# w7 streamed by single units in six buffers, four more label slots laid over early-stage tiles, and one half tile's x reload moved behind the turned rows

## What was changed

w7 is loaded by single units (up to 600 KB, 4800 B to a partition) into six buffers, where it was two units in three. The label ring gets four more slots, 17 in all; they lie in a new region, stage, which also holds tiles that only the earlier stages use (poolT, flat, hflat, wts, w5sb). The slots that are new to the ring late on are filled three steps apart from each other. The x loads that reuse the second half tile's slots are issued from step 0 on, four steps apart, behind the first reads of the turned rows, where they were issued ahead of them at step -13. The last chunk but one of the labels goes to VectorE and ScalarE together (kind V, where it was D), and SyncE stores the last two tiles' scores instead of GpSimd.

```diff
-    LSLOTS = 13
+    LSLOTS = 17
-    WSLOTS = 3
-    WUNITS = 2
-    NWB = (NU + WUNITS - 1) // WUNITS
+    WSLOTS = 6
     AHEAD = 2
-    WCOLS = WUNITS * QUAD * E
+    WCOLS = QUAD * E
...
-    KIND = ["PDPDV"[(n - FIRST_SHARED) % 5] if FIRST_SHARED <= n < NBT * LC - 2 else "D" for n in range(NBT * LC)]
+    KIND = ["PDPDV"[(n - FIRST_SHARED) % 5] if n >= FIRST_SHARED else "D" for n in range(NBT * LC)]
+    KIND[-2:] = "VD"
...
-    NARROW = LSLOTS - 6
+    FIRST_LATE = 13
+    NARROW = 7
     X_WIDE_DONE, X_DONE = DOTS[WIDE - 1][1] + L_FREE, DOTS[NS - 1][1] + L_FREE
...
-        free = L_END[L_BEFORE[n]] if L_BEFORE[n] is not None else X_WIDE_DONE if n < NARROW else X_DONE
+        free = (L_END[L_BEFORE[n]] if L_BEFORE[n] is not None else
+                X_WIDE_DONE + n if n < NARROW else X_DONE + 3 * (L_SLOT[n] - NARROW))
         L_LOAD.append(max(free, L_LOAD[-1] if n else free))
     def x_load_step(n):
         s, j = X_BEFORE[n] // PARTS, X_BEFORE[n] % PARTS
-        first = DOTS[s][1] + X_FREE
-        return first + 4 * j if 0 < first < SHIFT else first
+        first = DOTS[s][1] + X_FREE if s != 1 else 0
+        return first + 4 * j if 0 <= first < SHIFT else first
...
+        stage = sb("stage", [P, (LSLOTS - FIRST_LATE) * LR * E])
+        late = stage[:].rearrange("p (k r e) -> p k r e", r=LR, e=E)
+        lring = [early[:, k] for k in range(FIRST_LATE)] + [late[:, k] for k in range(LSLOTS - FIRST_LATE)]
...
             def l_load(n):
                 if L_BEFORE[n] is not None:
                     sp.wait_ge(*released(L_BEFORE[n]))
+                elif L_SLOT[n] >= FIRST_LATE:
+                    sp.wait_ge(h_ready, NBT)
                 else:
                     sp.wait_ge(x_used, WIDE if n < NARROW else NS)
...
+            for m in range(IN_PSUM, NBT):
+                for alone in (True, False):
+                    sp.wait_ge(*released(max(n for n in range((m + 1) * LC) if (KIND[n] == "D") == alone)))
+                sp.dma_start(out_v[m], score[:, m % 2, :]).then_inc(last_stored[m % 2], 16)
...
-            def w7_load(n):
-                k = BLOCKS[n][1]
-                a, z = UNIT_TILE[k * WUNITS] * E, UNIT_TILE[min((k + 1) * WUNITS, NU)] * E
-                if n >= WSLOTS:
-                    act.wait_ge(c_used, LAST[n - WSLOTS] + 1)
-                act.dma_start(wring[:, n % WSLOTS, 0:z - a], w7p[:, a:z]).then_inc(w7_in[n % WSLOTS], 16)
+            def w7_load(p):
+                u = p % NU
+                a, z = UNIT_TILE[u] * E, UNIT_TILE[u + 1] * E
+                if p >= WSLOTS:
+                    act.wait_ge(c_used, p - WSLOTS + 1)
+                act.dma_start(wring[:, p % WSLOTS, 0:z - a], w7p[:, a:z]).then_inc(w7_in[p % WSLOTS], 16)
...
-                    if q in FROM and FROM.index(q) + 2 < len(BLOCKS):
-                        w7_load(FROM.index(q) + 2)
+                    if q + WSLOTS - 1 < POS:
+                        w7_load(q + WSLOTS - 1)
```

More of the change, by code:

```diff
@@ L158, in folded @@
         return 0 if len(live(p)) == 2 or n == 1 else min(2, n - 1)
[L161 to L165, removed]
+    BUFFERS = [n for n in range(BUFS * -(-POS // NU)) if
                NU * (n // BUFS) + LAST_USE[n % BUFS] < POS]
@@ L237, in rec_kernel @@
     FIRST_SHARED = NBT * LC - TAIL_CHUNKS
-    KIND = ["PDPDV"[(n - FIRST_SHARED) % 5] if FIRST_SHARED <= n < NBT * LC - 2 else "D" for n in range(NBT * LC)]
+    KIND = ["PDPDV"[(n - FIRST_SHARED) % 5] if n >= FIRST_SHARED else "D" for n in range(NBT * LC)]
+    KIND[-2:] = "VD"
     IN_PSUM = NBT - 2
     L_END = [min(q for q in LABELS_BY if LABELS_BY[q] >= (n + 1) * LR) for n in range(NBT * LC)]
-    NARROW = LSLOTS - 6
+    FIRST_LATE = 13
+    NARROW = 7
     X_WIDE_DONE, X_DONE = DOTS[WIDE - 1][1] + L_FREE, DOTS[NS - 1][1] + L_FREE
+    assert X_DONE + 3 * (FIRST_LATE - NARROW) > DOTS[NS - 1][1] + LATE[H_OUT]
     L_WIDE = next(n for n in range(2 * NARROW, NBT * LC, NARROW) if L_END[n - 1 - NARROW] >= X_DONE - 1)
@@ L281, in sems, with staged @@
             return [sem(f"{name}{k}") for k in range(n)]
-        stream = sb("stream", [P, max(XSLOTS * T, LSLOTS * LR) * E])
+        stream = sb("stream", [P, max(XSLOTS * T, FIRST_LATE * LR) * E])
         xring = stream[:, 0:XSLOTS * T * E].rearrange("p (k t e) -> p k t e", k=XSLOTS, t=T)
-        lring = stream[:, 0:LSLOTS * LR * E].rearrange("p (k r e) -> p k r e", k=LSLOTS, r=LR)
+        early = stream[:, 0:FIRST_LATE * LR * E].rearrange("p (k r e) -> p k r e", k=FIRST_LATE, r=LR)
+        stage = sb("stage", [P, (LSLOTS - FIRST_LATE) * LR * E])
+        late = stage[:].rearrange("p (k r e) -> p k r e", r=LR, e=E)
+        lring = [early[:, k] for k in range(FIRST_LATE)] + [late[:, k] for k in range(LSLOTS - FIRST_LATE)]
+        taken = [0]
+        def staged(columns):
+            taken[0] += columns
+            assert taken[0] <= (LSLOTS - FIRST_LATE) * LR * E
+            return stage[:, taken[0] - columns:taken[0]]
         wring = sb("wring", [P, WSLOTS, WCOLS])
@@ L292, in rec_kernel @@
         hC = sb("hC", [P, 4, P])
-        poolT = sb("poolT", [P, NCH, 2, P])
-        flat = sb("flat", [P, 2, E])
+        poolT = staged(NCH * 2 * P).rearrange("p (c h l) -> p c h l", c=NCH, h=2)
+        flat = staged(2 * E).rearrange("p (k e) -> p k e", k=2)
         flat7 = sb("flat7", [P, E])
         f7T = sb("f7T", [P, 2, P])
-        hflat = sb("hflat", [P, E])
-        wts = sb("wts", [P, TT, 2, UB])
+        hflat = staged(E)
+        wts = staged(TT * 2 * UB).rearrange("p (t h b) -> p t h b", t=TT, h=2)
         out8 = sb("out8", [P, 4, E])
         score = sb("score", [P, 2, K])
-        w5sb = sb("w5sb", [P, 2 * NCH, E])
+        w5sb = staged(2 * NCH * E).rearrange("p (q e) -> p q e", q=2 * NCH)
         w68 = sb("w68", [P, 2, E])
@@ L329, in rec_kernel @@
         vl, vr, vp = (scratch[:, k * NT * VC:(k + 1) * NT * VC] for k in range(3))
-        last = (WSLOTS - 1) * WCOLS
+        last = (WSLOTS - 2) * WCOLS
         w8a, w6T = (scratch[:, last + k * NCH * E:last + k * NCH * E + NCH * (E + k)].rearrange(
@@ L396, in rec_kernel @@
         out_stored = sems("out_stored", 2)
+        last_stored = sems("last_stored", 2)
         dots = [small[:, k, :, 0:TT] for k in range(3)]
@@ L433, in l_load @@
                     sp.wait_ge(*released(L_BEFORE[n]))
+                elif L_SLOT[n] >= FIRST_LATE:
+                    sp.wait_ge(h_ready, NBT)
                 else:
                     sp.wait_ge(x_used, WIDE if n < NARROW else NS)
-                sp.dma_start(lring[:, L_SLOT[n]], label_v[n // LC, :, n % LC]).then_inc(l_in[L_SLOT[n]], 16)
+                sp.dma_start(lring[L_SLOT[n]], label_v[n // LC, :, n % LC]).then_inc(l_in[L_SLOT[n]], 16)
             def turned(b, row, pitch, rows, tiles):
@@ L527, in _ @@
                     l_load(n)
+            for m in range(IN_PSUM, NBT):
+                for alone in (True, False):
+                    sp.wait_ge(*released(max(n for n in range((m + 1) * LC) if (KIND[n] == "D") == alone)))
+                sp.dma_start(out_v[m], score[:, m % 2, :]).then_inc(last_stored[m % 2], 16)
+            for m in range(IN_PSUM, NBT):
+                sp.wait_ge(last_stored[m % 2], 16)
         @block.gpsimd
@@ L576, in scores_out @@
             def scores_out(m):
[L577 to L580, removed]
+                pool.wait_ge(*released((m + 1) * LC - 1))
                 pool.dma_start(out_v[m], score[:, m % 2, :]).then_inc(out_stored[m % 2], 16)
@@ L587, in products @@
                 pool.wait_ge(l_in[L_SLOT[n]], 16 * L_COUNT[n])
-                rows = lring[:, L_SLOT[n]]
+                rows = lring[L_SLOT[n]]
                 nc.gpsimd.tensor_tensor(rows, rows, out8[:, m % 4, :].unsqueeze(1).to_broadcast([P, LR, E]),
@@ L598, in _ @@
                     products(n)
-            for m in range(IN_PSUM, NBT):
-                scores_out(m)
             for b in range(2):
-                pool.wait_ge(out_stored[b], 16 * (NBT // 2))
+                pool.wait_ge(out_stored[b], 16 * (IN_PSUM // 2))
         @block.tensor
@@ L664, in unit @@
                 _, _, j0, n = UNITS[p % NU]
-                n_block = BLOCK_OF[p]
                 for b in live(p):
@@ L671, in unit @@
                 if folded(p):
-                    pe.wait_ge(w7_in[n_block % WSLOTS], 16 * (n_block // WSLOTS + 1))
-                first = UNIT_TILE[FROM[n_block] % NU]
+                    pe.wait_ge(w7_in[p % WSLOTS], 16 * (p // WSLOTS + 1))
                 for j in range(n):
-                    t = UNIT_TILE[p % NU] + j
                     rows = P if p % NU != SHORT else LAST_ROWS
-                    w = wring[0:rows, n_block % WSLOTS, (t - first) * E:(t - first + 1) * E]
+                    w = wring[0:rows, p % WSLOTS, j * E:(j + 1) * E]
                     for b in live(p):
@@ L716, in _ @@
                     pe.wait_ge(side_ev, ops[0])
-                    turn(hflat[:])
+                    turn(hflat)
                 for b in ended(F7_TURN, q):
```

(27 more changed lines are left out.)

## The computation

```python
# x: (1024, 50, 300)  label_embedding: (1024, 200, 300)  w7: (44850, 300), all float32
def attn_pool(x, mask, w_a, b_a, w_b):
    score = exp((x @ w_a + b_a) @ w_b)
    score = where(mask == 0, PAD, score)
    p = softmax(score, axis=1)
    return einsum('bne,bn->be', x, p[..., 0])
mask = sign(sum(abs(x), axis=2))[..., None]
q1, q2 = attn_pool(x, mask, w1, b1, w2), attn_pool(x, mask, w3, b3, w4)
h = concatenate([q1, q2], axis=1) @ w5 + b5            # (1024, 300)
f6 = h @ w6 + b6
iu, ju = triu_indices(300, k=1)                        # 44850 pairs
g = (v @ v.T)[iu, ju]
cross = h[:, iu] * h[:, ju] * g
f7 = cross @ w7 + b7
out8 = concatenate([f6, f7], axis=1) @ w8 + b8
return einsum('bu,bku->bk', out8, label_embedding)     # (1024, 200)
```

## Where the time went without the edit

| | before |
|---|---|
| median of 3 runs | 1790.78 us (1787.53 to 1796.14) |
| the profiled execution | 1793.0 us, span 1791.2 us |
| PE busy | 1581.8 us (88%) |
| DVE busy | 1424.8 us (80%) |
| ACT busy | 975.7 us (54%) |
| POOL busy | 138.4 us (8%) |
| DMA | 615.15 MB, mean 343 GB/s |
| SyncE's queue (q1) | 106181 packets, 368.24 MB |
| ScalarE's queue (q10) | 32176 packets, 242.32 MB |

### Its profile

The page is one execution under the profiler, slowest core; times in us unless marked ns, Lnnn a source line. Parts: engine busy times, 40 slices in busy tenths (PEclk is TensorE's granted clock), DMA queues, the critical chain, the costliest instruction groups (busy, mean ns, idle before and its releaser), DMA issues.

```text
span 1791.2 us, 24832 instructions
## 1 busy us (share of the span) xinstructions
PE 1581.8 (88%) x6936; PEld 1149.6 (64%) x6936; DVE 1424.8 (80%) x5496; ACT 975.7 (54%) x2913; POOL 138.4 (8%) x96
## 2 busy tenths in 40 slices
PE   1689899999999999999999999999999999988500
PEld 0366677677777777677777776777777777765300
DVE  8887698874697998989997986667787667678865
ACT  7565676766464645565565643445444434433685
POOL 4000000000000000000000000000000000001475
PEclk9899999999999999999999999999999999999855
DMA  7788775876799999999999899999899999999897
GB/s 289 298 326 311 273 262 223 335 270 240 284 343 361 398 357 370 381 410 340 394 348 399 321 396 386 401 329 339 349 391 366 334 325 403 316 386 411 342 418 313
DMA packets 140670, 615.15 MB, mean 343 GB/s; under 512 B 17504, under 2 KB 44253, under 8 KB 110069
## 3 DMA queue, kind: packets, MB, share of 16 engines
q1 hardware_dynamic: 106181, 368.24, 54.1%
q10 hardware_dynamic: 32176, 242.32, 35.2%
q0 software_dynamic: 2176, 3.01, 0.5%
HBM read 609.70 MB, written 3.79 MB: 343 GB/s over the span
## 4 chain that ended last, share of the span: by engine, by line
PE 67%; DMA 14%; DVE 12%; ACT 5%; issue 2%; POOL 0%; SPq 0%; ACTq 0%; DVEq 0%; POOLq 0%
PE bank L679 61%; DMA wring<-in_w7p 8%; DVE stream L1047 4%; DVE junk L926 3%; DMA stream<-in_label 3%; DVE cring L1026 3%; PE bank L632 2%; DMA stream<-in_x 2%; ACT stream L844 2%; PE bank L646 2%; ACT wring L833 1%; ACT absjunk L745 1%; PE bank L618 0%; POOL stream L589 0%; DMA hrows<-lefts 0%
## 5 line engine op out<-in xcount | busy, mean ns | idle before, releaser
L679 PE MATMUL bank<-wring,cring 128*128 128x300 f32 (+1 forms) x5616 | 1454.5, 420 | 56.1 <-ACT wring L833 29.9
L679 PEld LDWEIGHTS bank<-wring,cring 128*128 128x128 f32 (+1 forms) x5616 | 1070.0, 192 | 423.3 <-issue 45.6
L833 ACT ACTIVATE wring<-wring,gcol 128x300 f32<-128x300 f32 x1403 | 644.9, 533 | 709.2 <-DMA wring<-in_w7p 387.9
L1026 DVE TENSOR_TENSOR cring<-lefts,sring 128x1024 f32<-128x1024 f32 (+2 forms) x312 | 371.6, 1191 | 187.6 <-PE bank L679 173.1
L1047 DVE SCALAR_TENSOR_TENSOR stream<-stream,out 128x300 f32<-128x300 f32 x1200 | 490.0, 464 | 0.0
L926 DVE SCALAR_TENSOR_TENSOR junk<-stream,ubc 128x300 bf16<-128x300 f32 x784 | 319.5, 463 | 26.2 <-DMA stream<-in_x 26.2
L745 ACT ACTIVATE absjunk<-stream 128x300 bf16<-128x300 f32 x448 | 196.1, 440 | 8.1 <-DMA stream<-in_x 5.1
L1047 DVE SCALAR_TENSOR_TENSOR stream<-stream,bank 128x300 f32<-128x300 f32 x215 | 87.1, 460 | 35.0 <-DMA stream<-in_label 35.0
L1047 DVE DVE_READ_ACCUMULATOR stream<-stream,out 128x1 f32 x1200 | 97.1, 81 | 0.0
L632 PE MATMUL bank<-stream,wts 128*32 128x300 f32 x896 | 62.2, 429 | 37.2 <-DVE small L968 36.8
L589 POOL TENSOR_TENSOR stream<-stream,out 128x1500 f32<-128x1500 f32 x25 | 84.1, 3363 | 100.5 <-DMA stream<-in_label 100.5
(11 more groups left out here) (77 smaller groups left out, 387.5 us busy)
## 6 DMA issues: line engine op xcount, KB each, us to landing
stream<-in_label SPq DMA_DIRECT2D x320, 750.0 KB, 9.4
wring<-in_w7p ACTq DMA_DIRECT2D x169, 1200.0 KB, 8.7
stream<-in_x SPq DMA_DIRECT2D x64, 1050.0 KB, 12.7
sring<-hrows SPq DMA_DIRECT2D x152, 256.0 KB
wring<-in_w7p ACTq DMA_DIRECT2D x14, 900.0 KB, 8.0
wring<-in_w7p ACTq DMA_DIRECT2D x13, 600.0 KB, 4.2
wring<-in_w7p ACTq DMA_DIRECT2D x8, 750.0 KB, 7.8
wring<-in_w7p ACTq DMA_DIRECT2D x5, 1050.0 KB, 5.8
```

What stands on the lines that cost most here:

```text
L679: mm = pe.matmul(acc[b % 4][:, 0:E], cring[0:rows, p % CSLOTS, b % 2, j0 + j, :], w, start=(p == BEGIN[b] and j == 0), stop=(p == END[b] - ...
L833: ins = nc.scalar.activation(w, w, ACT.Copy, scale=gcol[:, t:t + 1])
L1026: nc.vector.tensor_tensor(cut(cring, p % CSLOTS, j0), in0, cut(sring, nb % SSLOTS, j0), ALU.mult).then_inc(c_ready, 1)
```

## A guess before measuring

TensorE was taken to bound the kernel from about 200 to 1570 us, the DMA engines both ends. Label slots 6 us, end 1, start 4 and fine w7 loads 1 summed to 12 us: 1779 us, between 1768 and 1793 us.

## Timing with the edit

Run time went down by 1.1%.

| | before | after |
|---|---|---|
| median | 1793.43 us (1787.53 to 1796.14) | 1773.46 us (1769.3 to 1774.7) |
| ratio to before | | 0.9889, 95% interval 0.9856 to 0.9922 |
| span of the profiled execution | 1791.2 us | 1772.9 us |
| PE / DVE / ACT busy | 1581.8 / 1424.8 / 975.7 us | 1577.8 / 1428.1 / 994.9 us |
| DMA | 615.15 MB, mean 343 GB/s | 615.18 MB, mean 347 GB/s |

What follows compares the result with a forecast made beforehand.

Steps and rivals of the forecast that it cites:

- w7's single units in six buffers: Fine w7 loads, taken to give little from about 200 to 1570 us while TensorE is full; 1 us in all.
- two full stretches: Profile rows from which the prediction took TensorE as busy 149 to 150 of 150 us from about 200 to 1570 us.
- The label slots: Towards the end: four more slots hold 3.1 MB of labels, fetched in the DMA dip or earlier; 6 us.
- the dip in the DMA rate after w7's end: After 1600 us, w7 over, all label slots full until the last tile's scores begin: 2.8 MB, or 6.6 us, lost.
- The end: After the last label, VectorE takes 3.95 + 1.95 us; sharing one of the two last chunks gives 1 us.
- The start: TensorE's 9.5 us between first units, 87.5 to 97.0 us: moving 4 MB of x behind the first turned rows gives 4 us.
- The other side: Some 100 single-user and crowded units each 0.2 us later as w7's packets shrink: 1800 us or more; slower had chance 0.13.

## Afterwards

### Why the prediction was right, and which of its steps were wrong

The prediction gave 1779 us, 12 us below the kernel before. Measured were 1773.46 us beside 1793.43, 20 us less (a ratio of 0.9889, 0.9856 to 0.9922). The time lay in the range and the direction was right, but two of its terms were much too small, two parts of the mechanism were wrong, and a loss of 11.4 us was missed. That the forecast came as near as it did is in part luck, as this loss took back much of what the two small terms left out. Below, TensorE's lead is how much earlier it starts the same one of the 5616 products of the units than in the kernel before, read from one execution of each kernel.

**The main cause is w7's single units in six buffers.** The prediction gave them 1 us, since it took TensorE to be busy 149 to 150 of every 150 us from 200 to 1570 us. Put alone on the kernel before, they took 12.1 us off by the medians (1781.57 beside 1793.63 us) and 9.5 us by the ratio of 0.9947 (0.9923 to 0.997); with pairs put back in the whole change the last product of the units came 9.0 us later and the kernel took 1782.62 us. The term was sized from two full stretches, and the waits lie elsewhere. Other stretches of the kernel before show them (length, busy us of PE, PEld, DVE, ACT and POOL, granted clock, DMA share, GB/s):

```profile
315.00:360.00 45.00, 41.48 (x201) 29.00 (x200) 38.44 (x159) 32.29 (x110) 3.49 (x6) 0.92 0.89 337
...
450.00:600.00 150.00, 147.34 (x628) 108.50 (x627) 124.60 (x484) 80.63 (x227) 3.49 (x6) 0.99 0.90 339
...
1050.00:1200.00 150.00, 145.42 (x568) 107.58 (x568) 101.75 (x344) 62.70 (x143) 3.46 (x6) 0.99 0.98 378
```

TensorE's products of the units stand still for 5.0 us up to 195 us, 3.4 up to 339, 2.1 up to 726, 5.0 up to 1120 and 5.6 up to 1584 (of the last, 3.0 us stay in the kernel after, where TensorE has other products to do). In the chain of waits of the kernel before a late w7 load stands ahead of each (start, length), behind the second also sums of x by ScalarE:

```profile
183.59 9.61 DMA wring<-in_w7p
...
313.32 10.96 DMA wring<-in_w7p
...
715.23 8.75 DMA wring<-in_w7p
...
1106.00 11.62 DMA wring<-in_w7p
...
1573.45 6.47 DMA wring<-in_w7p
```

A wait costs more than its own length. After the standstill up to 1120 us the granted clock of TensorE was 0.50 (1.2 GHz) and a product of the units came every 0.50 us; then the clock was 1.00 (2.4 GHz) again and one came every 0.25 us:

```profile
1120.20:1123.50 3.30, 3.30 (x8) 2.27 (x7) 0.00 (x0) 2.56 (x7) 0.00 (x0) 0.50 0.93 322
1123.60:1126.90 3.30, 3.30 (x14) 2.47 (x13) 1.19 (x6) 1.96 (x5) 0.00 (x0) 1.00 1.02 385
```

The 20 products behind that wait took 6.8 us where they take 5.05 us at the full clock, 1.7 us more. Behind the waits up to 195 us and up to 584 us it is 1.7 and 1.8 us. From 190 to 910 us TensorE worked 13.0 us at the half clock in the kernel before and 3.3 us in the kernel after; half of the difference, 4.8 us by this estimate, is in the lead of 14.7 us at product 2800. With the single units put alone on the kernel before it was 8.9 us, so 2.0 of that kernel's lead of 10.1 us. A busy share doesn't show this, as the slow products count as busy.

TensorE can't make such a wait good afterwards, because it is full. ScalarE's waits show the same (us in total, times, longest; kernel before, from 100 to 1570 us):

```profile
ACT wring L833 <- DMA wring<-in_w7p: 320.5, 84, 9.4
```

and in the kernel after, over the same stretch:

```profile
ACT wring L845 <- DMA wring<-in_w7p: 20.1, 12, 3.5
```

What counts is how early a buffer is asked for again. With six single buffers a load goes out when a unit ends and has the products of five more units until its own are due; a unit of four tiles with two users live is 8 products, 2.0 us (64 of them took 16.16 us in the chain), so 10.1 us. With pairs in three buffers it has two pairs, 8.1 us, and with five single buffers four units, also 8.1 us. ScalarE's scaling of the unit, four tiles of 0.53 us or 2.1 us, comes off each. The loads landed after 8.7 us (pairs, 1200 KB) and 7.3 to 7.6 us (single, 600 KB) in the median. With five buffers in the changed kernel TensorE's lead by the middle was -0.5 us, as with pairs, and the time 1789.07 us. So single units alone gain nothing; the fifth unit in flight does. One step isn't explained by this: a standstill of 3.1 us up to 584 us, behind a wait of VectorE for x, is 1.9 us or shorter in every other kernel run, those with pairs and with five buffers too, and in none of them does a stretch at the half clock follow. It is worth 2.9 to 4.6 us of lead, 3.4 us of the 13.0 us by which the last product came earlier with the single units alone. The kernel before was profiled once, so this may be a matter of that execution; its cause stays open. The SBUF for w7 is the same size with three pairs and six units.

**The label slots: the size about right, the way not.** Predicted were 6 us, mainly by filling the dip in the DMA rate after w7's end. With 13 slots in the changed kernel the last label packet came 101.2 us after the last product, with 17 slots 93.8 us, so 7.4 us, and 1781.46 us instead of 1773.46 in all. (In the kernels with 17 slots that time was 93.6 to 94.0 us, in those with 13 slots 101.2 to 102.3 us.) The dip wasn't filled. It went to 64, 12 and 195 GB/s in slices of 3.3 us (before: 173 and 107 in slices of 3.8 us):

```profile
GB/s 420 412 316 371 417 415 415 407 344 64 12 195 424 347 322 417 426 422 415 420 422 415 417 416 422 415 419 413 424 419 420 410 415 419 420 417 417 383 27 31
```

(DMA rate of the changed kernel in 40 slices of 1640 to 1773 us.) All slots are full there too: SyncE's label loads wait 46.2 of the 60 us from 1640 to 1700 us for one to be freed. What changed is how much was left: 36.1 MB of labels at the last product, where it had been 39.3 MB: 3.2 MB, about the 3.1 MB of four slots, or 7.6 us at 418 GB/s. With 13 slots 39.2 MB were left. The prediction allowed for loads "in the dip or earlier"; it was earlier.

**The end: 1 us predicted, 4.9 us measured, by another cause.** The predicted 1 us was for sharing one of the last two chunks. That gave nothing that shows: the last store is issued 3.3 us after the last label packet with and without it. With GpSimd storing, the end comes 7.0 us after the issue, with SyncE 2.1 us. With GpSimd the data had landed after 1.5 us, but its program closes with a DRAIN of 4.6 us that stands behind its wait for the store. The prediction read VectorE's 3.95 + 1.95 us of the chain and not the 7.0 us from the last store's issue at 1784.14 us to the end.

**The start: 4 us predicted; 1.9 us by product 900 and 3.5 us at the last.** The prediction read a gap of TensorE from 87.5 to 97.0 us and wanted part of these 9.5 us back by moving 4 MB of x behind the turned rows. There was no such gap. The chain of waits had only left TensorE for ScalarE and VectorE; by its timeline TensorE worked from 81.5 to 91.5 and from 93.4 to 95.7 us and stood idle for 1.9 and 1.3 us. The same two idle times stand in the kernel after. What came was an earlier first product, by 4.8 us against the changed kernel with x early. All kernels with x behind the turned rows have it 3.4 to 4.0 us ahead of the kernel before, the two with x early 1.2 and 1.3 us behind it. The gain needs w7 on time: with x moved but w7 by pairs TensorE was 1.7 us behind the kernel before by product 900, as late w7 loads then stood ahead of the waits. This part can't be told from zero by the times: with x early the ratio was 0.9881 to 0.9945, with the whole change 0.9856 to 0.9922. Its 3.5 us at the last product are those of one execution.

**A loss that wasn't forecast: 11.4 us of lead near 1190 us.** TensorE's lead fell from 19.5 to 8.1 us. VectorE waited for a turned-rows read, and SyncE's queue shows what stood ahead of it (start, time to issue, loads):

```profile
1130.37 17.77 SPq L450 DMA_DIRECT2D stream<-in_label  x13
1148.18 11.48 SPq L450 DMA_DIRECT2D stage<-in_label  x4
1159.77 6.34 SPq L484 DMA_DIRECT2D sring<-hrows  x2
```

The chain has the read itself and the products that it let go:

```profile
1162.24 26.18 DMA sring<-hrows
...
1189.73 10.46 PE bank L692 x34
```

Seventeen label loads, 13 MB or 31 us at 415 GB/s, stand ahead of it. The standstill of 10.0 us left its mark on the clock too, and that makes up the 11.4 us: the granted clock was 0.50 as TensorE began again, and half of the 3.3 us up to 1193 us was lost.

```profile
1189.80:1193.00 3.20, 3.20 (x7) 2.22 (x8) 3.20 (x12) 0.00 (x0) 0.00 (x0) 0.50 1.04 417
1193.10:1196.30 3.20, 3.20 (x14) 2.39 (x14) 3.20 (x14) 0.24 (x1) 0.00 (x0) 1.00 1.01 410
```

The new slots are filled three steps apart, and as labels are loaded in order, every later load waits behind the last of them, though its slot has long been free; then they all go at once. The Trainium skill, in DMA: Bandwidth & Descriptors, section "Queues, rings and completion order", says that each DMA engine takes the descriptors of a queue in ring order; the trace agrees, with 26.2 us to landing for a 256 KB read. All six kernels run with the new filling rule have a fall of 10 to 12 us (with 13 slots, with pairs and with x early too; with 13 slots it comes at 1133 us, behind ten label loads and a read of 32.4 us), and the kernel before with w7's units alone, which has the old rule, has none. The old rule has a loss of its own, 5.0 us of waiting for w7 at 1120 us, but only with pairs. The whole change without the new rule wasn't tried, so that it would be faster by these 11 us is likely and not shown.

**The other side didn't come.** The prediction feared that w7's smaller packets, 4800 B against the labels' 6000 B, would lose it its share of the engines. In the traces a 9600 B packet of w7 took 394 ns in the mean before and a 4800 B packet 203 ns after, 3% more per byte, and ScalarE's wait for w7 fell from 388 to 88 us. The Trainium skill, in DMA: Bandwidth & Descriptors, section "Queues, rings and completion order", has each DMA engine take turns between queues by packets, which would point the way that the prediction feared; but its packets hold several descriptors each, where the profile counts 128 packets to a load, and no run here shows by which of the two the turns go. Any loss of share is far below what the earlier loads win.

By the profiled executions the sum is whole: a lead of 14.7 us by the middle (10.1 us with w7's units alone), 4.8 more near 1120 us where a wait for w7 is gone, 11.4 lost behind the labels, 2.0 lost on balance from there to the last product, as the DMA engines become the limit, 7.4 from the slots and 4.9 from the store: 18.4, beside 18.3 us between the spans.

### What to carry to other kernels

Size a prefetch by the time from a buffer's release to its next use, beside the loads' landing time: with 2.1 us of scaling to come off the first figure of each, 8.1 us against 8.7 was too little here, 8.1 against 7.3 too, and 10.1 against 7.5 enough, the first and the last in the same memory. An engine that is busy 150 of 150 us in the stretches one looks at may still lose 3 to 5 us in a few bursts between them, and once it is the bound it doesn't win them back; look for each wait, not for the share, and for the granted clock behind it, which here added 1.7 us to a wait of 5.0. When a chain of waits leaves an engine, look at that engine's own timeline before calling the time between a gap. Loads that are issued in order should not be held back for one of them, as all that follow come in one burst ahead of whatever is urgent in the queue. And look at which engine's program closes last, and when its last wait ends.

### What was not expected of the hardware

GpSimd's DRAIN at the end of its program took 4.65 us where it stood behind the wait for the last store (4647 ns in the kernel before, in the one with the old end and in the one with w7's units alone), so a last store by GpSimd put the end 7.0 us behind its issue and one by SyncE 2.1 us.

Issuing a label load took SyncE 0.33 us while its queue had room, and 17.8 us for 13 loads, 1.4 us each, from 1130 to 1148 us, while the DMA engines were busy 99% of the time at 389 GB/s: the engine that issues is held as well, and with it every wait that it serves later.

TensorE's granted clock fell from 1.00 to 0.50 around standstills of 5.0 and 10.0 us and was still 0.50 when it had work again, for 3.4 us at 1120 us and 3.3 us at 1190 us. Half of that time was lost on top of each standstill.
